# Moving two chunks of weights and one dense product behind the turning of the attention's result

## The chip, the cores and the metric

One core of one Trainium2 chip. The metric is the device time of one execution in microseconds; a time of a kernel is the median of several runs.

## The reference

Sixteen items, each with 16 image patches and 128 text tokens of width 128. One layer: an embedding of the patches, a causal linear attention whose weights come from a second-order expansion of exp (8 heads of 16), and a feed-forward layer that picks rows out of two tables of 128 x 128 rows.

```python
h = concat([tok(x), txt], axis=1)
h = h + attn(layernorm(h))             # (1 + s + s*s/2) weights, causal, divided by their sum, @ w_out
q = layernorm(h)
s, idx = top_k(einsum(q @ Wq.T + bq, keys), 8)      # per head, in two halves of 128 keys
best_s, best = top_k(s[0][:, None] + s[1][None], 8)  # 64 rows for a token: 8 heads x 8
x = gelu(einsum(q, w_down[rows])) * softmax(best_s)
h = h + einsum(x, w_up[rows])
```

## The kernel before, in words

The tokens are 18 tiles of 128: two of patches and sixteen of text, one step each. A text step does attention, search and softmax for its tile. Its 64 rows a token are then used in one of two ways.

A **gathered** tile fetches its rows: GpSimd issues one indirect DMA for each of the 64 rows of a tile (`gather`, L439). VectorE takes 64 dot products with the down halves (`dots`, L694), ScalarE does the GELU (L480) and, after VectorE's `factors` (L702), scales the up halves (`scale_up`, L488), and TensorE adds them into PSUM (`sum_up`, L1062). This goes in quarters of 16 rows.

A **dense** tile fetches nothing. It builds a 128 x 128 table of weights for every token out of one-hot rows (`one_hots` on VectorE, L801 and L802; `weights` on TensorE, L1088, in 16 chunks of 8 tokens; `copy_weights` on ScalarE, L497), multiplies the whole down table by the query in 32 slices (`products`, L1103; `gelu_dense`, L507; `weigh` on VectorE, L813) and sums the up table with the result (`sums`, L1114). The tables stream in on SP's queue in slices of 256 KB (`stream_down`, `stream_up`).

Text steps come in groups of three, one dense step and two gathered ones, five full groups; the last has the dense step only, and the rest of its dense work and of the last rows is done behind the steps. The dense work of a group's tile is spread over the two gathered steps behind it (weights and products) and the next dense step (sums); the dots and sums of the rows of the group before are spread as quarters, three to a step (two in some cases).

The order is written by hand. Every engine's `step` calls `work(place)`, and on VectorE `hots(place)` and `weighs(place)`, at eight places, and lists say how many chunks, products, GELUs and so on go at each. WEIGHTS has one list for each gathered step, read by TensorE and by ScalarE's copies; PRODUCTS is TensorE's; GELUS is ScalarE's for the second gathered step. In a gathered step:

- Place 0 lies behind the scores of the attention. On ScalarE `scale_up` of the first quarter lies between places 0 and 1.
- Place 1 on TensorE lies between the product of the attention weights with the values and the turning of the attention's result (L1180); on ScalarE it lies ahead of the copy of the turned result (L551), behind which the GELU of the second quarter stands (L480).
- Place 2 on TensorE lies behind the product with the output weights (L1182) and the `sum_up` of the first quarter, and ahead of the query's turning (L1187); on ScalarE ahead of the copy of the turned query (L557). The scores of the search (L1198) wait for that copy and for the copies of all chunks up to place 3.

```python
# TensorE, in step()
work(1)
pe.wait_ge(s_on, f + 1)
nc.tensor.transpose(B[:, 0:P], on_b[:], ident[:]).then_inc(s_onT_p, 1)
pe.wait_ge(s_onT, f + 1)
mm(B[:, P:2 * P], onT[:], wout[:], start=True, stop=True).then_inc(s_y_p, 1)
if three[0]:
    sum_up(*three[0])
work(2)
pe.wait_ge(s_q2, f + 1)
```

VectorE writes the attention's result (L886), then does one-hots of place 1 (three chunks in the first gathered step, one in the second), the factors of the second quarter (L702), the residual with the output product (L898), the layernorm, and the one-hots, dots or weighing of place 2, and then looks for the maxima of the scores (L729).

Four waits hold the dense work in order. Chunk s of the weights waits for the one-hots of s, which lie in a ring of four buffers, and, since the chunks take two PSUM banks in turn, for ScalarE's copy of chunk s - 2 (at places under 4). Product s waits for the GELU of s - 2, whose bank it takes. The weighing waits for the copies of all 16 chunks, then for its slice's GELU. On SP the loads of slices 5 to 7 wait for all 16 chunks, and that of slice s from 8 on for product s - 8.

Of the kernel before, what the change touches and what calls it, by code (L numbers as in the profile page):

```python
# [72 lines left out]
def program(nc, patches, txt, tok_w, tok_b, w_q, w_kv, w_out, wq_ffn, bq, keys, table,  # L73
            down_t, up_t, out):
    ctx = ExitStack()
    with ctx:
# [366 lines left out]
            for t in range(GATHERED_TILES):  # L443
                gather(t)

        WEIGHTS = [[2, 2, 2, 0, 1, 2, 2, 1], [2, 0, 2, 0, 0, 0, 0, 0]]

        VIA_X = range(6, 8)
        HOTS = [[2, 3, 3, 0, 2, 2, 0, 0], [3, 1, 0, 0, 0, 0, 0, 0]]
        PRODUCTS = [[0, 0, 0, 0, 0, 0, 0, 2], [0, 1, 3, 2, 10, 6, 3, 5]]  # L450
        GELUS = [0, 3, 3, 2, 10, 6, 3, 5]
        WEIGHED = [0, 0, 8, 0, 7, 6, 5, 6]
        SUM = [5, 4, 5, 0, 7, 0, 2, 9]

# [9 lines left out]
        def spread(kind, i, counts, start=0, **how):  # L464

            def at(place):
                first = start + sum(counts[:place])
                kind(i, range(first, first + counts[place]), **how)
            return at

        @block.scalar
        def _(act):
# [10 lines left out]
            def scale_up(t, q, first=0, last=CH):  # L483

                act.wait_ge(s_vals, t * QUARTERS + (q + 1))
                for k in range(q * CH + first, q * CH + last):
                    up = rows[:, k, D:2 * D]
                    ins = nc.scalar.activation(up, up, ACT.Copy, scale=vals[:, k:k + 1])  # L488
                    if k % 4 == 3:
                        ins.then_inc(s_scaled, 1)  # L490
# [10 lines left out]
            def gelu_dense(i, slices):  # L501

                for s in slices:
                    act.wait_ge(s_prod_p, i * SLICES + (s + 1))
                    if s >= GELU_BUF:
                        act.wait_ge(s_weighed, i * SLICES + (s - GELU_BUF + 1))
                    nc.scalar.activation(act_x[:, s % GELU_BUF, :], X[:, s % 2, :],  # L507
                                         ACT.Gelu_apprx_tanh).then_inc(s_gelu, 1)
# [90 lines left out]
            def gathered_step(i, j):  # L599
                f = i * GROUP + 3 + j  # L600
                front = spread(copy_weights, i, WEIGHTS[j], j * sum(WEIGHTS[0]))
                back = spread(gelu_dense, i, GELUS) if j else nothing

                def work(place):
                    front(place)
                    if j and place == 7:

                        first, each = SLICES - GELUS[7], CH // (GELUS[7] - 1)
                        for n in range(GELUS[7]):
                            gelu_dense(i, [first + n])  # L610
                            if n < GELUS[7] - 1:
                                scale_up(three[2][0], three[2][2], n * each, (n + 1) * each)
# [421 lines left out]
        def _(pe):  # L1034
# [193 lines left out]
            def gathered_step(i, j):  # L1228
                f = i * GROUP + 3 + j
                counts, start = WEIGHTS[j], j * sum(WEIGHTS[0])  # L1230
                back = spread(products, i, PRODUCTS[j], j * sum(PRODUCTS[0]))

# [81 lines left out]
```

## Time and profile before

| | us |
|---|---|
| median of 3 runs | 1075.8 |
| lowest and highest | 1074.66, 1079.23 |
| profiled execution, device time | 1072.02 |
| its span, first to last instruction | 1070.3 |

Busy shares of the span: TensorE 85%, VectorE 84%, GpSimd 72%, ScalarE 52%. The granted clock of TensorE is 0.909 on average. The engines work beside one another, so no share by itself says what sets the end: for that one reads which wait ends last at a place. In rows of the timeline the first two numbers are the start and the duration, "xN" counts merged instructions, and the brackets at the end give the idle time of the engine ahead of them and what ended it. In fp32 TensorE does each matmul as two instructions.

### The profile page before, as it was taken

To read this page: it belongs to the slowest core of one execution; us is meant where nothing else is said; L and a number is where in the kernel's file an instruction comes from. 1 tells how busy PE (TensorE), PEld (TensorE's weight loads), DVE (VectorE), ACT (ScalarE), POOL (GpSimd) and SP (SyncE) were. 2 spreads that over 40 slices of the span, in tenths; PEclk is the share of its full clock that TensorE was granted. 3 is DMA by queue.
4 is the path that set the end of the run, shared out by engine and by line. 5 is a ranking of instruction groups with operands and counts; after the bars stand their busy time and mean duration, and the time that the engine had idled before them with its cause. 6 is when DMAs were issued, how large, how long until landed. Compare 5 with 4: busy or idle time off the path is not lost.

```text
span 1070.3 us, 20950 instructions
## 1 busy us (share of the span) xinstructions
PE 908.5 (85%) x6408; PEld 706.6 (66%) x6408; DVE 895.0 (84%) x4744; ACT 556.3 (52%) x1436; POOL 767.0 (72%) x787
## 2 busy tenths in 40 slices
PE   8688757799977799988789997779997879997998
PEld 5344435578764668775559785558785557876898
DVE  2878859889879889888979888979988988878886
ACT  2104535467275557364557545556645546725783
POOL 1377777777777777777777777777777777777750
PEclk7798869799989699998889998979998979998999
DMA  2133344398745379765369764349884339876596
GB/s 99 47 107 107 104 137 124 104 301 296 246 146 163 97 248 310 238 200 159 106 211 325 248 212 155 103 149 329 262 256 153 103 102 303 295 244 197 184 367 215
DMA packets 98834, 207.46 MB, mean 194 GB/s; under 512 B 19489, under 2 KB 24354, under 8 KB 98722
## 3 DMA queue, kind: packets, MB, share of 16 engines
q0 software_dynamic: 36864, 100.71, 31.2%
q1 hardware_dynamic: 61282, 105.15, 28.7%
q8 instruction: 51, 0.84, 0.3%
q14 instruction: 61, 0.50, 0.1%
q10 hardware_dynamic: 576, 0.26, 0.1%
HBM read 204.87 MB, written 1.18 MB: 193 GB/s over the span
## 4 chain that ended last, share of the span: by engine, by line
PE 63%; DVE 16%; ACT 9%; issue 6%; POOL 4%; DMA 2%; DVEq 0%
PE X L1114 16%; PE X L1103 15%; PE ACC L1062 11%; PE A L1088 8%; PE A L1198 4%; POOL rows L439 4%; ACT rows L488 4%; DVE stage L802 3%; DVE stage L801 3%; ACT gd L497 2%; PE B L1175 2%; DVE top_i L732 2%; DMA stage<-in_down_t 2%; DVE top L729 1%; PE B L1132 1%
## 5 line engine op out<-in xcount | busy, mean ns | idle before, releaser
L439 POOL DMA_INDIRECT rows<-in_table,idx x768 | 761.8, 992 | 262.7 <-issue 231.9
L488 ACT ACTIVATE rows<-rows,vals 128x128 f32<-128x128 f32 x768 | 234.1, 392 | 11.4 <-DVE vals L702 11.4
L1103 PE MATMUL X<-q2Td,stage 128*128 128x128 f32 x1536 | 194.8, 284 | 25.4 <-ACT stage L507 18.4
L1103 PEld LDWEIGHTS X<-q2Td,stage 128*128 128x128 f32 x1536 | 184.7, 195 | 35.0 <-issue 23.0
L1088 PE MATMUL A<-stage 64*128 64x128 f32 x1344 | 121.6, 340 | 77.6 <-issue 59.5
L1114 PEld LDWEIGHTS X<-stage,gd 128*128 128x128 f32 x1536 | 174.7, 192 | 5.5 <-issue 4.8
L694 DVE CUSTOM_DVE_ANT_0 rows<-rows,qin 128x128 f32<-128x128 f32 x768 | 167.1, 287 | 13.4 <-DMA rows<-in_table,idx 13.4
L1114 PE MATMUL X<-stage,gd 128*128 128x128 f32 x1536 | 177.0, 275 | 0.5 <-DMA stage<-in_up_t 0.5
L1062 PE MATMUL ACC<-rows,ident 128*128 128x512 f32 x352 | 173.3, 633 | 0.0
L1088 PEld LDWEIGHTS A<-stage 64*128 64x128 f32 x1344 | 107.8, 239 | 95.8 <-issue 75.2
L497 ACT COPY gd<-A 128x512 f32<-128x512 f32 x168 | 89.5, 592 | 154.5 <-PE A L1088 154.2
L813 DVE TENSOR_TENSOR gd<-gd,stage 128x512 f32<-128x512 f32 x192 | 125.7, 693 | 39.8 <-ACT stage L507 28.5
L507 ACT ACTIVATE stage<-X 128x512 f32<-128x512 f32 x192 | 113.7, 595 | 72.9 <-PE X L1103 70.1
L802 DVE TENSOR_SCALAR stage<-number,scal 128x128 f32<-128x128 f32 x384 | 137.6, 359 | 0.0
L801 DVE TENSOR_SCALAR stage<-number,scal 128x128 f32<-128x128 f32 x384 | 114.4, 298 | 10.3 <-ACT scal L592 10.1
L1062 PEld LDWEIGHTS ACC<-rows,ident 128*128 128x128 f32 x352 | 68.9, 207 | 71.2 <-issue 67.8
L729 DVE MAX8 top<-A 128x8 f32<-128x128 f32 x288 | 61.1, 285 | 19.1 <-PE A L1198 19.1
L732 DVE FIND_INDEX8 top_i<-top,A 128x8 uint32<-128x128 f32 x288 | 76.9, 291 | 0.0
L1198 PE MATMUL A<-mt,q2T 128*128 128x512 f32 x144 | 66.1, 602 | 10.8 <-ACT q2T L557 10.8
L694 DVE DVE_READ_ACCUMULATOR2_ANT x<- 128x1 f32 x768 | 63.1, 82 | 0.0
L1198 PEld LDWEIGHTS A<-mt,q2T 128*128 128x128 f32 x144 | 25.9, 190 | 39.7 <-issue 25.8
L1040 PE MATMUL X<-ones_b 128*128 128x512 bf16 x186 | 47.3, 417 | 1.3 <-DVE ones_b L971 1.3
(154 smaller groups left out, 828.9 us busy)
## 6 DMA issues: line engine op xcount, KB each, us to landing
stage<-in_down_t SPq DMA_DIRECT2D x192, 256.0 KB, 4.9
stage<-in_up_t SPq DMA_DIRECT2D x192, 256.0 KB, 4.1
rows<-in_table,idx POOLq DMA_INDIRECT x768
h<-in_txt SPq DMA_DIRECT2D x16, 64.0 KB, 4.0
gd<-in_patches SPq DMA_DIRECT2D x2, 384.0 KB, 4.9
out<-res SPq DMA_DIRECT2D x10, 64.0 KB
gd<-in_wq_ffn SPq DMA_DIRECT2D x1, 512.0 KB, 5.5
gd<-in_keys SPq DMA_DIRECT2D x1, 512.0 KB, 6.2
```

The source lines that it names most:

```text
L439: nc.gpsimd.indirect_dma_start(rows[:, k, :], None, table, bass.IndirectOffsetOnAxis(ap=idx[:, j, k:k + 1], axis=0)).then_inc(s_rows[c], 16)
L488: ins = nc.scalar.activation(up, up, ACT.Copy, scale=vals[:, k:k + 1])
L507: nc.scalar.activation(act_x[:, s % GELU_BUF, :], X[:, s % 2, :], ACT.Gelu_apprx_tanh).then_inc(s_gelu, 1)
L694: last = nc.vector.tensor_tensor_reduce(rows[:, k, 0:D], rows[:, k, 0:D], qin[:, t % QIN_BUF, :], 1.0, 0.0, ALU.mult, ALU.add, x[:, k:k + 1])
L801: nc.vector.tensor_scalar(hot_i[:, buf, n, :], number[:], i_of, None, ALU.is_equal)
L802: last = nc.vector.tensor_scalar(hot_w[:, buf, n, :], number[:], j_of, w_of, ALU.is_equal, ALU.mult)
L813: nc.vector.tensor_tensor(part, part, act_x[:, s % GELU_BUF, :], ALU.mult).then_inc(s_weighed, 1)
L1062: last = mm(ACC[:], ident[:], rows[:, 4 * n:4 * n + 4, D:2 * D], start=n == 0, stop=n == NK // 4 - 1)
L1088: last = mm(weight_bank(s, h)[:, n * P:(n + 1) * P], hot_i[r, buf, n, :], hot_w[r, buf, n, :], start=True, stop=True)
L1103: last = mm(X[:, s % 2, n * P:(n + 1) * P], w[:, n, :], q2Td[:], start=True, stop=True)
L1114: last = mm(X[:, 0, 0:D], gd_j[:, s * SL + n, :], w[:, n, :], start=False, stop=s * SL + n == E - 1)
L1198: mm(A[:, a, :], q2T[:], mt[:, a // 2, (a % 2) * 512:(a % 2 + 1) * 512], start=True, stop=True).then_inc(s_sc_p, 1)
```

## The change

In the first gathered step of a group two chunks of weights (2 and 3) go from place 1 to place 2, which has four then. In the second gathered step one dense product (slice 2) goes from place 1 to place 2, which has four then, and three GELUs (slices 0 to 2) go from place 1 to place 2, which has six then. Place 1 is empty on TensorE and ScalarE in both steps. The one-hots and the weighing on VectorE stay where they are.

```diff
-        WEIGHTS = [[2, 2, 2, 0, 1, 2, 2, 1], [2, 0, 2, 0, 0, 0, 0, 0]]
+        WEIGHTS = [[2, 0, 4, 0, 1, 2, 2, 1], [2, 0, 2, 0, 0, 0, 0, 0]]
 
         VIA_X = range(6, 8)
         HOTS = [[2, 3, 3, 0, 2, 2, 0, 0], [3, 1, 0, 0, 0, 0, 0, 0]]
-        PRODUCTS = [[0, 0, 0, 0, 0, 0, 0, 2], [0, 1, 3, 2, 10, 6, 3, 5]]
-        GELUS = [0, 3, 3, 2, 10, 6, 3, 5]
+        PRODUCTS = [[0, 0, 0, 0, 0, 0, 0, 2], [0, 0, 4, 2, 10, 6, 3, 5]]
+        GELUS = [0, 0, 6, 2, 10, 6, 3, 5]
```

## Rows read from the trace of the kernel before

**Rows 1.** The chain that ended last, its last long piece: start, us, what

```profile
1038.86 28.60 PE X L1114 x256
```

**Rows 2.** GpSimd's gathers: ns min/median/max, first and last start, idle us, times

```profile
L439 POOL DMA_INDIRECT rows<-in_table,idx x768: 942/946/2161, 41.0 to 1035.6; - x192
...
  issue: 231.9, 761
```

**Rows 3.** Timeline, first gathered steps, groups 1, 3, 4, 5: eighth gather, ninth dot

```profile
141.52 0.95 POOL L439 DMA_INDIRECT rows<-in_table,idx  x1 [0.30 <-issue]
...
144.26 0.29 DVE L694 CUSTOM_DVE_ANT_0 rows<-rows,qin 128x128 f32<-128x128 f32 x1 [8.21 <-DMA rows<-in_table,idx]
...
474.47 0.94 POOL L439 DMA_INDIRECT rows<-in_table,idx  x1 [0.30 <-issue]
...
477.46 0.28 DVE L694 CUSTOM_DVE_ANT_0 rows<-rows,qin 128x128 f32<-128x128 f32 x1
...
638.88 0.99 POOL L439 DMA_INDIRECT rows<-in_table,idx  x1 [0.30 <-issue]
...
645.57 0.28 DVE L694 CUSTOM_DVE_ANT_0 rows<-rows,qin 128x128 f32<-128x128 f32 x1
...
804.58 0.94 POOL L439 DMA_INDIRECT rows<-in_table,idx  x1 [0.30 <-issue]
...
812.53 0.28 DVE L694 CUSTOM_DVE_ANT_0 rows<-rows,qin 128x128 f32<-128x128 f32 x1
```

**Rows 4.** Timeline of the fourth group's first gathered step (one of five alike)

```profile
644.75 4.78 ACT L488 ACTIVATE rows<-rows,vals 128x128 f32<-128x128 f32 x16
...
649.96 3.83 PE L1088 MATMUL A<-stage 64*128 64x128 f32 x32 [3.61 <-issue]
...
654.80 0.28 ACT L551 COPY q2T<-B 128x128 f32<-128x128 f32 x1
...
655.23 0.18 DVE L702 TENSOR_TENSOR vals<-g,wts 128x16 f32<-128x16 f32 x1 [1.59 <-ACT g L480]
...
655.47 3.60 PE L1062 MATMUL ACC<-rows,ident 128*128 128x512 f32 x8
655.67 0.29 DVE L898 TENSOR_TENSOR h<-h,B 128x128 f32<-128x128 f32 x1 [0.26 <-PE B L1182]
...
662.72 0.47 ACT L557 ACTIVATE q2T<-B,ident,tri 128x128 f32<-128x128 f32 x1
...
664.52 3.47 DVE L729 MAX8 top<-A 128x8 f32<-128x128 f32 x16 [0.36 <-PE A L1198]
```

**Rows 5.** Timeline of the fourth group's second gathered step (one of five)

```profile
704.09 1.06 ACT L507 ACTIVATE stage<-X 128x512 f32<-128x512 f32 x2
...
704.81 2.05 PE L1103 MATMUL X<-q2Td,stage 128*128 128x128 f32 x8 [3.03 <-ACT stage L507]
...
707.80 0.18 DVE L702 TENSOR_TENSOR vals<-g,wts 128x16 f32<-128x16 f32 x1 [2.52 <-ACT g L480]
...
708.29 5.38 PE L1062 MATMUL ACC<-rows,ident 128*128 128x512 f32 x8
708.54 0.29 DVE L898 TENSOR_TENSOR h<-h,B 128x128 f32<-128x128 f32 x1 [0.56 <-PE B L1182]
...
713.61 2.06 PE L1088 MATMUL A<-stage 64*128 64x128 f32 x32
...
714.81 2.05 ACT L497 COPY gd<-A 128x512 f32<-128x512 f32 x4 [7.05 <-PE A L1088]
...
718.97 1.16 PE L1103 MATMUL X<-q2Td,stage 128*128 128x128 f32 x8 [1.33 <-DMA stage<-in_down_t]
...
720.13 2.05 PE L1103 MATMUL X<-q2Td,stage 128*128 128x128 f32 x16
...
723.46 0.69 DVE L729 MAX8 top<-A 128x8 f32<-128x128 f32 x3
```

**Rows 6.** Busy time by stretch; granted clock third from the end

```profile
708.40:711.90 3.50, 3.50 (x6) 1.43 (x6) 2.98 (x17) 0.00 (x0) 2.59 (x4) 0.50 0.41 117
```

## The prediction

> **What bounds the kernel now.** I read the chain that ended last, then GpSimd's line of gathers, then the two gathered steps of the fourth group in order of time. The chain ends with TensorE's last dense group, whose sums close the program [rows 1]; it starts when the step before it is done, so time saved in the steps moves the end one for one, as long as nothing else paces them. GpSimd is what else there is: its 768 gathers run from 41.0 to 1035.6 us, and the idle time ahead of them is the 0.3 us of an issue, 761 times [rows 2]. It never waits for a buffer, so its pace is fixed, and the steps can't go faster than the rows land.
>
> How close they are to it shows where the first gathered step of a group takes the second eight rows of its middle quarter [rows 3]. In the first group VectorE waits there, and starts 1.79 us after the gather's end (142.47 to 144.26); I take that as the landing time. By it the third group could start at 477.20 and starts at 477.46: slack 0.26 us. In the fourth it is 641.66 against 645.57, slack 3.91; in the fifth 807.31 against 812.53, slack 5.22. So what the first two groups save is nearly all eaten by the gathers, and the last three can use what they save, within these slacks.
>
> **First gathered step.** TensorE does chunks 2 and 3 ahead of the turning: it waits 3.61 us for their one-hots and takes 3.83 us at the slow end of its clock [rows 4]. ScalarE's copy of the turned result starts at 654.80, the GELU of the middle quarter behind it, and VectorE waits 1.59 us for that GELU and 0.26 us for the product with the output weights: 1.85 us of wait with its own work done [rows 4]. After the change TensorE turns the result at once. ScalarE is free of its scaling at 649.53 and copies then; VectorE finds both ready, and its residual comes 1.85 us earlier. That is all VectorE can gain there: its one-hots cover the rest.
>
> TensorE now has the sum of 16 rows ahead of chunks 2 to 5. It starts 0.67 us after the copy (654.80 to 655.47): 650.2. Its length is the unknown. It takes 3.60 us in this step, right behind the chunks, and 5.38 us in the second gathered step, where the granted clock is 0.50 for most of it [rows 4, 5, 6]. Without the chunks ahead of it, it starts cold; at the low clock throughout it would be twice 3.60, 7.2 us. I take 6.0, near the 5.38 of the same work after the same idleness, and somewhat above since still less work precedes it. Then chunk 2 starts at 656.2. Banks alternate between chunks 2, 3 and 4, 5, so chunk 4 waits for the copy of chunk 2: 1.16 us a chunk (half of the 2.06 for two, with its tail) and 1.07 us a copy (a little over half of 2.05) [rows 5] give 656.2 + 1.16 + 1.07 + 1.16 + 1.07 + 1.07 = 661.7 for the last copy, which the copy of the query follows. From there to the first maximum is 664.52 - 662.72 = 1.80 [rows 4]: 663.5 against 664.52, **1.0 us earlier** (chunk 3 and copy 3 run beside 2 and 4). Bounds: with 3.60 VectorE itself decides, 664.52 - 0.36 - 1.85 = 662.3, 2.2 us earlier; with 7.2, 0.2 us later. The one-hots of chunks 6 and 7 reuse the buffers of 2 and 3, which are now read until 657.4 and 658.4. That is 5 us ahead of the maxima, and I cost it at nothing; if VectorE came to them earlier, it would wait about 1 us, still ahead of the scores.
>
> **Second gathered step.** TensorE waits 3.03 us for ScalarE's first GELU and does product 2 in 2.05 us; the third GELU stands ahead of the copy of the turned result. VectorE waits 2.52 + 0.56 = 3.08 us [rows 5]. After the change the copy takes the place of that first GELU, at 704.1, and the sum starts at 704.8 instead of 708.3. With 6.0 us for it the last two chunks start at 710.8 instead of 713.61.
>
> Then the change gives some back. The six GELUs now stand behind the copies of the last chunks, and products 2 to 5 wait for them in turn, where two products ran right behind the chunks before. From the chunks' start: 3.25 us until the copies' end (714.81 + 2.05 - 713.61); 0.53 for the first GELU (1.06 for two); three products at 1.03 and the fourth with the query's turning, 1.16 (718.97 to 720.13), 4.25 in all; then as before from 720.13 to 723.46, 3.33 [rows 5]. Sum 11.36, so the maxima start at 722.2 against 723.46: **1.3 us earlier**. GELUs of 0.53 keep up with products of 1.03, and the wait for slice 5's load (1.33 us before product 5) is gone, since that load waits for the last chunk only, which is 2.8 us earlier. Bounds: a sum of 3.60 gives 719.8, 3.7 us earlier; 7.2 gives 723.4, 0.1 us earlier. VectorE's weighing waits for the first GELU instead of the copies, inside this path.
>
> **The queues.** SP holds slice 10's load until product 2 is done, now at about 715.6 instead of 706.9; but it stands behind slices 5 to 9, which went out after the chunks' end at 715.67, so it isn't later than before. GpSimd waits for the sums, which come earlier. Nothing is added or taken away in number: the same chunks, products, GELUs and copies.
>
> **The sum.** A group gains 1.0 + 1.3 = 2.3 us. The first two have their gain cut to 0.26 by the rows' landing. Then 0.26 + 2.3 = 2.6 at the fourth group (slack 3.91), 4.9 at the fifth (slack 5.22), and the fifth's own 2.3 goes to the end uncut: 7.2 us. The profiled execution took 1072.02 us, 1070.3 of it span, and would take 1064.8. It is 3.8 us under the median of 1075.8; taken off the median: **1068.6 us**. Bounds: nothing if the sum stays at the low clock, 5.22 + 2.2 + 3.7 = 11.1 if it never falls, 1064.7.
>
> **Rivals.** (1) *The sums run cold all through.* What the turning saves is then spent by the moved sums, 7.2 us each, and the maxima start within 0.2 us of now: about 1075.5. For it: with the chunks or the product gone from the place, TensorE does only the turning and the output product in the idle stretch ahead. Against: in the second step the same sum got full speed before its end (5.38, not 7.2).
>
> (2) *The gathers pace the fifth group too.* Its slack of 5.22 us is one execution's, and the median is 3.8 us above it; if that difference comes from slower gathers, the slack is gone. Then only 0.26 and the last group's 2.3 remain: 1073.2. Against: the gap from gather to use grows by 1.3 to 3.7 us from group to group in [rows 3], so the steps are the slower ones late in the run.
>
> (3) *Slower: products 2 to 7 of the second gathered step run at the low clock.* The change opens a gap on TensorE between the last chunk and product 2, 3.25 + 0.53 - 2.06 = 1.7 us. If the clock falls in it, six products cost 1.03 us more each: 6.2 - 1.3 = 4.9 us later per second step, against 1.0 earlier per first, so 3.9 a group and 19.5 in five groups, for lateness isn't cut by the gathers: 1095. It decides at whether the gap is long enough. After an idle time of 1.33 us a product took 1.16 us, which is 2.4 GHz; after 3.03 us one took 2.05, 1.2 GHz [rows 5]; 1.7 lies nearer the former. The Trainium skill (TensorE: Matmul & The Clock Gate, section HAM oscillation — how this bites in real kernels) says that waits between bursts of matmuls send the clock back to its low level, so that every burst starts cold. By that rule this rival's time would stand, and so would the first's; the trace agrees for the long gap and not for the short one.
>
> **Chances.** My forecast 0.52 (it takes in sums of 3.6 to 6.6 us), rival (1) 0.22, rival (2) 0.18, rival (3) 0.08. A measurement of this kernel tells about 0.5%, 5.4 us, from no change; the runs shown spread over 4.6 us. The forecast lies beyond that, rivals (1) and (2) within: faster 0.52, same 0.40, slower 0.08. The range runs from the forecast's best bound, 1065, to rival (1) at 1076, and leaves rival (3) out.
>
> **What would show it.** Right: VectorE's waits for the GELU and for the output product are gone in both steps; the turning stands within 0.5 us of the attention result; the sum of the first step takes 5 to 7 us; the maxima start 1 us earlier in each step measured from the attention result; in the third group VectorE waits for rows; GpSimd's gathers end where they did, and the program some 7 us earlier. Wrong: sums of 7 us with the maxima where they were; slow products behind the last chunk; VectorE waiting for rows in the fifth group as well; or a query copy held up by the six GELUs ahead of it.

## The result and the profile after

The changed kernel takes 1071.8 us (median of 20 runs, 1067.35 to 1074.33), the kernel before 1076.34 us beside it (20 runs, 1071.12 to 1081.24): ratio 0.9954, 95% interval 0.9938 to 0.997. It is 4.5 us faster, 0.46% by the ratio: inside the stated range, a little under the 0.5% that the prediction set as a bound, and 0.63 of the gain that it forecast.

The profiled execution after took 1071.88 us (span 1070.2), the one of before 1072.02: nearly the same, since the one of before was among its shortest runs. So these two profiles side by side can't show where the 4.5 us lie (run 3 below, of middle length, says more). They show which waits went and which came.

The chain that ended last, as shares of the span by engine, in the kernel after:

```profile
POOL 55%; PE 18%; issue 18%; DVE 6%; ACT 2%; DMA 0%; POOLq 0%; DVEq 0%
```

And in the kernel before:

```profile
PE 63%; DVE 16%; ACT 9%; issue 6%; POOL 4%; DMA 2%; DVEq 0%
```

The chain no longer runs through the steps but through GpSimd's gathers. The ninth dots of groups 3 to 5 in the timeline after, which answer to [rows 3]:

```profile
481.06 0.29 DVE L694 CUSTOM_DVE_ANT_0 rows<-rows,qin 128x128 f32<-128x128 f32 x1 [2.17 <-DMA rows<-in_table,idx]
...
648.44 0.29 DVE L694 CUSTOM_DVE_ANT_0 rows<-rows,qin 128x128 f32<-128x128 f32 x1 [2.18 <-DMA rows<-in_table,idx]
...
815.79 0.29 DVE L694 CUSTOM_DVE_ANT_0 rows<-rows,qin 128x128 f32<-128x128 f32 x1 [2.24 <-DMA rows<-in_table,idx]
```

VectorE waits for rows in every group, the fourth and fifth too. The slack of 3.91 and 5.22 us in [rows 3] is gone, though the ninth dots come some 3 us later than there: the gathers are later still. They start 2.0 us later in this execution, as they do in one of the unchanged kernel (run 3), and take 5.9 us longer from there. GpSimd's line of gathers after, as [rows 2]:

```profile
L439 POOL DMA_INDIRECT rows<-in_table,idx x768: 942/946/2163, 43.0 to 1043.5; - x192
```

First to last start is 1000.5 us against 994.6. Least and middle duration are as before; some are longer. The profile page gives 767.7 us busy after and 761.8 before for the same 768 gathers. What a gather takes over the middle 0.946 us is called its hold in what follows; summed over all gathers the holds are 41.6 us after and 35.7 before. The fourth group's first gathered step after, as [rows 4], with what runs ahead of it:

```profile
641.44 3.82 PE L1088 MATMUL A<-stage 64*128 64x128 f32 x32 [1.48 <-DVE stage L802]
...
646.27 4.78 ACT L488 ACTIVATE rows<-rows,vals 128x128 f32<-128x128 f32 x16
...
650.58 0.29 DVE L886 TENSOR_TENSOR on_b<-B,rden 128x128 f32<-128x128 f32 x1
650.92 0.47 PE L1180 MATMUL B<-ident,on_b 128*128 128x128 f32 x1 [3.31 <-DVE on_b L886]
651.43 0.27 ACT L551 COPY q2T<-B 128x128 f32<-128x128 f32 x1 [0.38 <-PE B L1180]
652.34 5.12 PE L1062 MATMUL ACC<-rows,ident 128*128 128x512 f32 x8
656.25 0.16 DVE L702 TENSOR_TENSOR vals<-g,wts 128x16 f32<-128x16 f32 x1
656.33 0.28 DVE L898 TENSOR_TENSOR h<-h,B 128x128 f32<-128x128 f32 x1
...
657.39 2.06 PE L1088 MATMUL A<-stage 64*128 64x128 f32 x32
...
663.31 0.47 ACT L557 ACTIVATE q2T<-B,ident,tri 128x128 f32<-128x128 f32 x1
...
665.11 3.47 DVE L729 MAX8 top<-A 128x8 f32<-128x128 f32 x16 [0.36 <-PE A L1198]
```

The turning starts 0.05 us after the attention result, VectorE's two waits are gone, the sum takes 5.12 us. From the end of the attention result to the maxima it is 14.24 us (665.11 - 650.87) instead of 16.53. But the result itself comes later: from the start of VectorE's masking of the weights (L875) to it, 7.6 us instead of 5.34, since the ninth dot waits 2.18 us. Together 21.9 in both kernels. The granted clock (third from the end) of the chunks of place 0, in which nothing was changed, in the kernel after:

```profile
641.40:645.30 3.90, 3.86 (x33) 3.46 (x33) 3.90 (x18) 2.39 (x4) 3.29 (x3) 0.56 0.32 94
```

The same chunks in the kernel before, in two pieces of 1.16 us:

```profile
640.80:643.80 3.00, 2.32 (x32) 1.97 (x32) 3.00 (x11) 2.31 (x5) 2.39 (x3) 1.00 0.39 117
```

Before it was 2.4 GHz, after it is mostly 1.2, and TensorE idles 1.48 us ahead of them in both. The same chunks take 3.6 to 4.0 us in all five groups after; before they take 2.32 us in three groups and about 4 in groups 1 and 3. ScalarE's scaling of 4.78 us stands behind their copies and starts 4.83 us after the chunks (646.27 - 641.44) against 3.91. The fourth group's second gathered step after, as [rows 5]:

```profile
701.01 3.44 PE L1175 MATMUL B<-va,pT 128*128 128x17 f32 x16
...
705.27 0.48 PE L1180 MATMUL B<-ident,on_b 128*128 128x128 f32 x1 [0.82 <-DVE on_b L886]
...
706.69 5.25 PE L1062 MATMUL ACC<-rows,ident 128*128 128x512 f32 x8
707.02 0.16 DVE L702 TENSOR_TENSOR vals<-g,wts 128x16 f32<-128x16 f32 x1
707.11 0.28 DVE L898 TENSOR_TENSOR h<-h,B 128x128 f32<-128x128 f32 x1
...
711.87 2.06 PE L1088 MATMUL A<-stage 64*128 64x128 f32 x32
...
713.08 2.05 ACT L497 COPY gd<-A 128x512 f32<-128x512 f32 x4 [6.92 <-PE A L1088]
...
715.78 5.44 PE L1103 MATMUL X<-q2Td,stage 128*128 128x128 f32 x32 [1.85 <-ACT stage L507]
...
716.95 0.60 ACT L507 ACTIVATE stage<-X 128x512 f32<-128x512 f32 x1 [0.82 <-PE X L1103]
...
718.61 0.60 ACT L507 ACTIVATE stage<-X 128x512 f32<-128x512 f32 x1 [1.07 <-PE X L1103]
...
720.32 0.60 ACT L507 ACTIVATE stage<-X 128x512 f32<-128x512 f32 x1 [1.11 <-PE X L1103]
...
721.25 0.60 ACT L507 ACTIVATE stage<-X 128x512 f32<-128x512 f32 x1 [0.34 <-PE X L1103]
...
724.40 3.26 DVE L729 MAX8 top<-A 128x8 f32<-128x128 f32 x16
```

Here too both waits of VectorE are gone and the turning follows at once. Two things were given back. The product of attention weights and values (L1175) takes 3.44 us where it took 1.86, so that the result comes 6.55 us after the masking instead of 5.34. It is as slow in the second steps of all five groups after, and in one of five before (two in run 3). And the four products behind the last chunks take 5.44 us, not the 4.25 priced. TensorE idles 1.85 us ahead of them, and each GELU starts when its product ends: the first 1.17 us after the products' start, the next ones 1.66, 1.71 and 0.93 us later. So the second and third product were slow. The granted clock of these two stretches:

```profile
715.00:718.40 3.40, 2.62 (x17) 2.65 (x18) 2.00 (x3) 1.73 (x4) 2.79 (x3) 0.77 0.77 198
718.40:721.80 3.40, 3.40 (x24) 3.40 (x24) 1.39 (x2) 1.74 (x4) 2.49 (x4) 0.73 1.03 379
```

Each holds a part at 2.4 GHz and a part at 1.2. Result to maxima is 19.19 us against 20.05: 0.86 won, 1.21 lost ahead of it.

### The profile page after: what moved, and what is told of

Same layout as the page of the kernel before. It is cut to its first block, busy times and chain, and to the rows that moved or that the text cites. A ratio compares the mean times of both kernels' runs of the same rounds, so it can differ in the third digit from the quotient of the medians.

```text
span 1070.2 us, 20950 instructions
## 1 busy us (share of the span) xinstructions
PE 922.6 (86%) x6408; PEld 716.6 (67%) x6408; DVE 895.7 (84%) x4744; ACT 557.1 (52%) x1436; POOL 772.9 (72%) x787
## 4 chain that ended last, share of the span: by engine, by line
POOL 55%; PE 18%; issue 18%; DVE 6%; ACT 2%; DMA 0%; POOLq 0%; DVEq 0%
POOL rows L439 55%; PE X L1103 5%; PE X L1114 5%; PE ACC L1062 2%; DVE stage L802 1%; PE A L1198 1%; PE A L1088 1%; ACT gd L497 1%; DVE stage L801 1%; PE B L1175 1%; PE X L1040 1%; DVE top_i L732 1%; ACT rows L488 1%; DVE rows L694 0%; DVE top L729 0%
## 5 line engine op out<-in xcount | busy, mean ns | idle before, releaser
L439 POOL DMA_INDIRECT rows<-in_table,idx x768 | 767.7, 1000 | 264.4 <-issue 233.7
L1103 PEld LDWEIGHTS X<-q2Td,stage 128*128 128x128 f32 x1536 | 189.1, 200 | 22.9 <-issue 20.1
L694 DVE CUSTOM_DVE_ANT_0 rows<-rows,qin 128x128 f32<-128x128 f32 x768 | 167.7, 287 | 22.7 <-DMA rows<-in_table,idx 22.7
L1062 PE MATMUL ACC<-rows,ident 128*128 128x512 f32 x352 | 179.5, 652 | 0.0
L813 DVE TENSOR_TENSOR gd<-gd,stage 128x512 f32<-128x512 f32 x192 | 126.8, 693 | 49.6 <-ACT stage L507 48.8
L1088 PE MATMUL A<-stage 64*128 64x128 f32 x1344 | 112.9, 322 | 55.2 <-issue 33.9
L1088 PEld LDWEIGHTS A<-stage 64*128 64x128 f32 x1344 | 99.4, 223 | 74.0 <-issue 53.0
L1062 PEld LDWEIGHTS ACC<-rows,ident 128*128 128x128 f32 x352 | 71.4, 214 | 75.2 <-issue 71.7
```

What stands on the lines that cost most here:

```text
L439: nc.gpsimd.indirect_dma_start(rows[:, k, :], None, table, bass.IndirectOffsetOnAxis(ap=idx[:, j, k:k + 1], axis=0)).then_inc(s_rows[c], 16)
L694: last = nc.vector.tensor_tensor_reduce(rows[:, k, 0:D], rows[:, k, 0:D], qin[:, t % QIN_BUF, :], 1.0, 0.0, ALU.mult, ALU.add, x[:, k:k + 1])
L813: nc.vector.tensor_tensor(part, part, act_x[:, s % GELU_BUF, :], ALU.mult).then_inc(s_weighed, 1)
L1062: last = mm(ACC[:], ident[:], rows[:, 4 * n:4 * n + 4, D:2 * D], start=n == 0, stop=n == NK // 4 - 1)
L1088: last = mm(weight_bank(s, h)[:, n * P:(n + 1) * P], hot_i[r, buf, n, :], hot_w[r, buf, n, :], start=True, stop=True)
L1103: last = mm(X[:, s % 2, n * P:(n + 1) * P], w[:, n, :], q2Td[:], start=True, stop=True)
```

## The experiments

Three questions: which half of the change gives the gain, do the gathers take part of it, and why did they become slower.

**1. The chunks alone.** Against the kernel before:

```diff
-        WEIGHTS = [[2, 2, 2, 0, 1, 2, 2, 1], [2, 0, 2, 0, 0, 0, 0, 0]]
+        WEIGHTS = [[2, 0, 4, 0, 1, 2, 2, 1], [2, 0, 2, 0, 0, 0, 0, 0]]
```

> Only the two chunks move. Theory A (the changed profile read as it stands: the first gathered step gains its whole 2.2 us from the attention's result to the maxima, the second only 0.9 and loses 1.2 ahead of it to slow attention products): this half alone gives all of the gain, 3 to 6 us less than before, and VectorE waits for rows in the first gathered steps of most groups. Rival B (by the waits removed, 3.08 us in the second step against 1.85 in the first): this half gives less than half of the 4.5 us, under 2 us.

Measured: 1071.91 us against 1076.28, ratio 0.9968 (0.9943 to 0.9992). Gathers from 40.9 to 1041.9 us, waits for rows of 0.86 to 2.01 us in groups 2 to 5; result to maxima 14.3 us in the first step, about 20.1 in the second, where the result comes after 6.55 us in all groups. So this half alone brings the waits for rows, and the slow attention products in every group. The gain of 4.4 us is in theory A's range; the interval still admits B's.

**2. The product and the GELUs alone.** Against the kernel before:

```diff
-        PRODUCTS = [[0, 0, 0, 0, 0, 0, 0, 2], [0, 1, 3, 2, 10, 6, 3, 5]]
-        GELUS = [0, 3, 3, 2, 10, 6, 3, 5]
+        PRODUCTS = [[0, 0, 0, 0, 0, 0, 0, 2], [0, 0, 4, 2, 10, 6, 3, 5]]
+        GELUS = [0, 0, 6, 2, 10, 6, 3, 5]
```

> Only the product and the GELUs move. Theory A: within 1.5 us of before, either way; from the attention's result to the maxima of the second gathered step 19.2 us in place of 20.07, but 6.55 in place of 5.34 from the masked weights to the result. Rival B: 2.5 us or more faster.

Measured: 1072.97 us, ratio 0.9974 (0.9951 to 0.9997); gathers 41.3 to 1038.3, no wait for rows after the first group. In the second step the result comes after 5.34 us and the maxima 19.4 later: 0.6 to 0.7 us won. The 6.55 us that one theory expected here did not come; they come with the chunks. In the first step, in which this half changes nothing, result to maxima is 17.45 us in groups 2 to 5, 1 us longer, and the chunks of place 0 run slow in all of them, as after. So this half alone brings those. Neither theory's pair of gains held, and the two ratios are too near one another to rank the halves; runs 7 and 8 do that.

**3. The kernel before, once more.** Nothing edited.

> The kernel before, unchanged, for a second profile. Theory A: the profile shown was one of the fast ones; in one nearer to the median VectorE waits for rows in the first gathered steps of later groups as well, or the gathers take longer in all (first to last start over 997 us, where 994.6 were seen). Rival B: the same slack of some 5 us in the fifth group as in the profile shown, so the difference of the medians comes from elsewhere.

Measured: 1076.24 us. GpSimd's line in this execution:

```profile
L439 POOL DMA_INDIRECT rows<-in_table,idx x768: 940/946/2142, 43.0 to 1042.7; - x192
...
  PE ACC L1062: 2.7, 7
```

Gathers take 999.7 us, so theory A's second sign came; its first did not, for VectorE waits for none of them in groups 2 to 5: ninth dots start 4.54 to 7.01 us after the eighth gather's end. GpSimd itself waits for buffers seven times, 2.7 us in all. The holds are 40.4 us here, near the 41.6 of the kernel after. From the first dense step's masking to the last dense step's it is 845.9 us, in the kernel after 841.9, in the profiled execution of before 842.4. In an execution of middle length the steps of before are the slower side, and the slack of [rows 3] is one execution's. Beside this one the kernel after is 4.3 us shorter in span: 0.4 ahead of the first dense step, 2.7 in the first group and 1.3 in the other four together.

**4. A gap between the weighings.** After the change, with VectorE waiting for each weighing (L813) to be written before the next instruction:

```diff
                     nc.vector.tensor_tensor(part, part, act_x[:, s % GELU_BUF, :], ALU.mult).then_inc(s_weighed, 1)
+                    dve.wait_ge(s_weighed, i * SLICES + (s + 1))
```

> The changed kernel; VectorE waits after each weighing for that weighing's own end, so no two of them run without a gap. Theory A (a gather is held up while VectorE runs two-input instructions without a gap): the gathers of over 2.1 us go away, the time that gathers take over 0.946 us each falls from 42 us by 5 us or more, and VectorE pays some 0.1 us for each of 192 weighings, so the time stays within 4 us of the changed kernel's. Rival B (gathers are long where the table's loads fill the DMA engines): the gathers keep their lengths, the last gather starts within 2 us of where it did.

Measured: 1071.51 us, ratio 0.9956 (0.9936 to 0.9977), as without the gap. Gathers of over 2.1 us fall from 5 to 2 and those of 1.45 us or more from 20 to 5, but the sum of the holds only from 41.6 to 40.4 us: in place of few long holds there are many of 0.2 to 0.4 us. Both theories missed. Only the second group waits for rows (0.93 us), and yet a group takes 167.3 us, as in the kernel after: the first step is then 5.34 + 15.8, the second 6.55 + 19.85. The gathers need 166.0 us a group here, so it is the steps that set the pace. The edit itself slows VectorE: two weighings now lie 0.03 us apart where they overlapped by 0.08, about 0.1 us for each of 192.

**5 and 6. Fewer gathers, without and with the change.** The same edit in both; from the second tile on one row in eight is not fetched, and an old one is used in its place:

```diff
-                    for k in range(c * K, (c + 1) * K):
+                    for k in range(c * K, (c + 1) * K - (1 if t else 0)):
...
-                        dve.wait_ge(s_rows[k // K], t * (16 * K) + 16 * K)
+                        dve.wait_ge(s_rows[k // K], t * (16 * (K - 1)) + 16 * K)
```

> The kernel before, with one of eight gathers of every head left out from the second tile on; the row of that place keeps what the tile before left, so the gathered tiles' results differ. Theory C (the steps, not the gathers, set the pace of the kernel before from the second group on; the gathers only wait in its first group): a few us faster than before, 3 to 10, from the first group's wait of 8 us and from shorter stretches of the gathers. Rival D (the gathers pace it already): 15 us or more faster.

> The changed kernel with the same gathers left out. Theory C (the change's gain is cut by the gathers' pace): 9 us or more faster than the kernel before with the same left out, two times the 4.5 us and more, since each of five groups then keeps its 2.2 us of the first step, less what slow matmuls cost in the second. Rival D (the steps gain only some 4.5 us in all, the gathers cut nothing): 3 to 6 us faster than the kernel before with the same left out.

Measured: 1072.31 us without the change (10 runs, 1070.74 to 1076.53), 1061.15 with it (4 runs, 1060.07 to 1065.56). GpSimd's line with the change:

```profile
L439 POOL DMA_INDIRECT rows<-in_table,idx x680: 941/947/2157, 41.3 to 1012.6; - x170
...
  PE ACC L1062: 90.8, 16
```

GpSimd now waits for the sums, 90.8 us in all (101.2 without the change), so it paces nothing behind the first group (there VectorE still waits 7.28 us for a row). The change is then worth 11.2 us instead of 4.5, as theory C expected. Every execution of run 6 lies at least 5.2 us under every one of run 5, but run 6 has only four, and they spread over 5.5 us. By the two profiles (11.5 us apart) 2.0 of that lie ahead of the first dense step, 4.2 in the first group, 1.1 in each of the other four and 0.9 behind. The 2.0 can't be the change's: it touches nothing there, and of either kernel one profiled execution reaches that step at 86.6 us and one past 88. The second group's first gathered step with the change shows what is left where no row is late:

```profile
307.35 4.78 ACT L488 ACTIVATE rows<-rows,vals 128x128 f32<-128x128 f32 x16
...
309.70 0.48 PE L1180 MATMUL B<-ident,on_b 128*128 128x128 f32 x1 [1.00 <-DVE on_b L886]
...
312.03 0.25 ACT L551 COPY q2T<-B 128x128 f32<-128x128 f32 x1
...
312.33 0.79 PE L1182 MATMUL B<-wout,q2T 128*128 128x128 f32 x2 [2.16 <-ACT q2T L551]
...
312.92 5.40 PE L1062 MATMUL ACC<-rows,ident 128*128 128x512 f32 x8
```

TensorE turns the result at once, but ScalarE is at its scaling until 312.1, and TensorE waits 2.16 us for the copy: 15.97 us from result to maxima, not 14.25. So the 14.25 of the kernel after is no gain of 2.3 us; the late row gave ScalarE time to finish. (In groups 3 and 5 of run 6 it is 14.27 too, though no row is late: there the attention products take 3.44 us, and the result comes after 6.8 and 7.2 us.)

**7 and 8. Each half alone with fewer gathers.** The edits of runs 1 and 2, each on the kernel of run 5:

```diff
+        WEIGHTS = [[2, 0, 4, 0, 1, 2, 2, 1], [2, 0, 2, 0, 0, 0, 0, 0]]
```

> Only the two chunks move, with the same gathers left out. Theory C: most of the gain, 6 to 11 us under the kernel before with the same left out, from 2.2 us in each first step; Rival D: 2 to 4 us.

```diff
+        PRODUCTS = [[0, 0, 0, 0, 0, 0, 0, 2], [0, 0, 4, 2, 10, 6, 3, 5]]
+        GELUS = [0, 0, 6, 2, 10, 6, 3, 5]
```

> Only the product and the GELUs move, with the same gathers left out. Theory C: 0 to 5 us under the kernel before with the same left out (0.7 us from the attention's result to the maxima in each second step, taken back in part by slow sums in the first). Rival D: 2 to 4 us.

Measured: 1066.55 us for the chunks (8 runs), 5.8 under run 5 and just below the range expected; 1071.22 for the products (10 runs), 1.1 under it, as theory C expected. The halves add up to 6.9, the whole is 11.2. A part of the difference shows in run 8: its first steps take 17.4 us from result to maxima in groups 2 to 5, where run 5 takes 16.38. There the sum behind the chunks takes 4.9 us instead of 3.6. That is 4.2 us in four groups, which run 6, with 14.26 to 15.97 us, doesn't lose, and would account for nearly all of the missing 4.3; no run tests it, and four executions of run 6 leave some of the 4.3 to chance.

**9. Thinner table slices.** After the change, streams load 128 of 512 columns of each slice, over a buffer set to zero at the start; the dense tiles use zeros for the rest:

```diff
-                    sp.dma_start(wbuf(s), down_t[s, :, :]).then_inc(s_table[s % WBUF], 16)
+                    sp.dma_start(wbuf(s)[:, 0:P], down_t[s, :, 0:P]).then_inc(s_table[s % WBUF], 16)
...
+            nc.vector.memset(stage[:], 0.0)
```

> The changed kernel, whose loads of both tables bring a quarter of each slice (the first 128 of 512 columns; the rest of the buffers stays zero, set once at the start, so the dense tiles' results differ). Theory A (VectorE holds the gathers up): the time that gathers take over 0.946 us each stays within 6 us of the 42 us, the period of a group within 1 us of 167.4, first to last gather within 6 us of 1000.5. Rival B (the loads that fill the DMA engines hold them up): it falls under 30 us, and first to last gather under 990.

Measured: 1075.19 us, with the first gather at 48.8 us (6 to 8 us late, behind the zeroing). Mean DMA traffic falls from 194 to 123 GB/s, and the gathers still take 1000.0 us, with 41.3 us of holds. Groups take 165.6 to 170.1 us, so theory A's 167.4 within 1 us held for one group in four; its two other signs came. Traffic of the tables is not what lengthens the gathers.

**10. The kernel after, once more.** Nothing edited.

> The changed kernel again, for a second profile. Theory C (its gathers pace it): VectorE waits for rows in the first gathered step of three or more of the groups 2 to 5 again, and first to last gather is 997 to 1003 us. Rival D: no such waits, and the groups' period comes from the steps.

Measured: 1071.83 us; gathers 1002.4 us long, waits for rows of 2.20 to 3.47 us in groups 2 to 5. As theory C expected; the waits are no accident of one execution. The holds are 43.4 us.

**11. Shorter weighings.** After the change, each weighing takes 128 of 512 columns; the dense tiles' other columns stay unweighed:

```diff
-                    part = gd[:, s * SL * P:(s + 1) * SL * P]
-                    nc.vector.tensor_tensor(part, part, act_x[:, s % GELU_BUF, :], ALU.mult).then_inc(s_weighed, 1)
+                    part = gd[:, s * SL * P:s * SL * P + P]
+                    nc.vector.tensor_tensor(part, part, act_x[:, s % GELU_BUF, 0:P], ALU.mult).then_inc(s_weighed, 1)
```

> The changed kernel, whose VectorE weighs only the first 128 of the 512 columns of each slice (the other three quarters of the dense weights stay without the GELU's factor, so the dense tiles' results differ). Theory A (a gather is held up while VectorE runs two-input instructions without a gap): the gathers' time over 0.946 us falls from 42 to 44 us to 35 or less, the gathers of over 2.1 us among the weighing go away, and the kernel gains 4 us or more on the changed one's 1071.8. Rival B (the gathers are long for reasons of their own, at the same places in each group): the time over 0.946 us stays at 40 us or more, and the kernel, paced by its gathers, within 2 us of the changed one.

Measured: 1065.32 us (4 runs), ratio 0.9901 (0.9875 to 0.9927). GpSimd's line:

```profile
L439 POOL DMA_INDIRECT rows<-in_table,idx x768: 940/946/2132, 41.3 to 1024.0; - x192
...
  PE ACC L1062: 6.2, 10
```

With as many gathers as ever, they take 982.7 us instead of 1000.5, 6.2 of it waits for the sums. The holds fall from 41.6 to 20.3, by more than theory A asked; VectorE waits for no row after the first group. Gathers that run beside a weighing have 17.5 us of the holds in the kernel after (17.7 in run 10) and 1.4 here. So VectorE's weighing is behind some two fifths of the holds. In the kernel before that share is 12.4 us (13.7 in run 3). How they touch, in the timeline after:

```profile
752.63 0.94 POOL L439 DMA_INDIRECT rows<-in_table,idx  x1 [0.30 <-issue]
752.74 2.48 DVE L813 TENSOR_TENSOR gd<-gd,stage 128x512 f32<-128x512 f32 x4
753.88 2.16 POOL L439 DMA_INDIRECT rows<-in_table,idx  x1 [0.30 <-issue]
...
755.79 0.69 DVE L813 TENSOR_TENSOR gd<-gd,stage 128x512 f32<-128x512 f32 x1 [0.57 <-ACT stage L507]
756.34 0.96 POOL L439 DMA_INDIRECT rows<-in_table,idx  x1 [0.30 <-issue]
```

The gather that starts under four weighings without a gap takes 2.16 us and ends only after the last of them (752.74 + 2.48 = 755.22); the next one, in a gap, takes 0.96. The Trainium skill (SBUF — State Buffer, section Who interferes with whom) says that a VectorE instruction with both inputs in SBUF contends with a GpSimd instruction that reads SBUF. This trace agrees, with 2.16 us beside the weighings and 0.94 and 0.96 around them: both inputs of the weighing lie there, and the list of rows that a gather reads too. The run also takes 0.4 us off each of 192 weighings, which may shorten the steps by itself, so its 6.5 us (5.7 by the two ratios to the kernel before) are not all shown to be the gathers'. But groups 2 to 5 take 166.0 us each on the mean, and 165.9 in run 6, where the gathers were got out of the way by other means; in the kernel after it is 167.4.

## Why the prediction was right in sign and range, and where its sum was off

**Waits and turning: right.** In both steps VectorE's waits of 1.85 and 3.08 us are gone and the turning stands right behind the result.

**"Its pace is fixed": wrong, the step that failed.** Already in the kernel before GpSimd did wait for buffers; the view that [rows 2] is taken from goes on with 1.8 us of waiting, six times, for TensorE's sums:

```profile
  PE ACC L1062: 1.8, 6
```

And an engine that hardly waits has no fixed pace for that. Its instructions lengthen with what VectorE does beside them (run 11). In the two profiles after, the holds are 41.6 and 43.4 us, in the two before 35.7 and 40.4; beside the weighing 17.5 and 17.7 against 12.4 and 13.7. So the changed order makes them somewhat longer, by less than the first pair of profiles suggests. A slack read from one execution, 3.91 and 5.22 us, was then taken as what the last three groups could use. Every group waits for rows after, and the gathers, which were to end where they did, end 7.9 us later (2.0 of it by the later start). In run 3, with nothing changed, they end 7.1 us later. The term that was mis-sized is the cut by the gathers: the forecast has 11.5 uncut and 7.2 with it, 4.3; the runs have 11.2 and 4.5, so 6.7, known to a few us.

**First step: too much, and its measure was misleading.** Result to maxima was to fall by 1.0 us and fell by 2.1 to 2.3 (3.1 in the third group), its best bound; but that holds where the result comes late. Where it doesn't, it fell by 0.3 to 0.7 (15.68 to 16.05 in runs 6 and 7, against 16.38 in run 5), though the sum took 5.3 to 5.5 us, less than the 6.0 priced. The time at which ScalarE is free was taken as it stood, and moved: the chunks of place 0 run at the low clock now, and the scaling starts 0.92 us later.

**Second step: too much.** 1.3 us was forecast; result to maxima gives 0.86 in the kernel after, with a sum of 5.25 us instead of 6.0. Priced with 5.25 the step should have given about 2.0; the products took 1.2 us of it, and the attention products ahead, costed at nothing, took 1.2.

**The sum.** 2.3 us for each of five groups gave 11.5 uncut, and run 6 lies 11.2 under run 5. That agreement is partly luck: by the profiles the first group gains 4.2 and the others 1.1 each, and 2.0 of the difference stand where nothing was changed. The place of the gain was forecast wrong too. The first two groups were to keep 0.26 us and the last three 6.9. By the two profiles of each kernel the first group falls from 173.6 and 175.1 us to 172.4 and 172.5, and the other four stay about as long as they were, 167.2 and 167.7 us each on the mean before and 167.4 twice after. So that the time fell inside the range is in part luck as well.

**The rivals.** (1) fell: sums took 5.1 to 5.6 us (up to 6.3 in run 10), not 7.2. (2) came true in the main: the gathers pace every group after, and with fewer of them the change is worth 11.2 us. But in run 3 the gathers were slower and the fifth group still had slack. This rival's 1073.2 us lies nearer the result than the forecast's 1068.6. (3) came true for two products out of six in the fourth group, at 0.65 us each instead of 1.03, which is far from turning the sign. By the rule of the Trainium skill cited there (TensorE: Matmul & The Clock Gate, section HAM oscillation — how this bites in real kernels), every burst behind such a wait starts at the low clock. The trace after differs, and decides: behind 1.85 us of idleness the first product still ran at full speed and the next two did not, and behind 1.48 us the chunks of place 0 ran at full speed before and mostly at half after.

**Left open.** Why matmuls in which nothing was changed fall to the low clock: the chunks of place 0 when the product and the GELUs move (in groups 2 to 5 of runs 2 and 8) or the two chunks (in all groups of run 7, though not of run 1), the second step's attention products when the two chunks move (runs 1 and 7). Why the holds of the gathers grow in run 4 in number as they shrink in length. And how much of the lost gain is the gathers' and how much the clock's: runs 6 and 11 put some 1.4 us of a group's 167.4 on the gathers (an estimate from the means above), while run 4, with hardly a wait for rows, has the same time, though its own edit costs VectorE time. No version without left-out work was clearly faster than the changed kernel.

## What to carry to other kernels

An engine with hardly a wait isn't one with a fixed pace: look at the spread of one instruction's duration, at what the neighbour does during the long ones, and at a second execution, before a slack is spent. When work is moved out from behind a wait, ask where the low clock goes, since it may land on matmuls ahead that nobody edited. And measure a step from a point that the change can't move: from the attention result the first step gained 2.3 us, from the masking nothing.

## What was not expected of the hardware

An indirect gather of 128 rows takes 0.946 us on GpSimd beside most work and up to 2.16 us beside VectorE's weighings, products of two SBUF operands of 128x512. It is held over several such instructions if they come without a gap; and with a gap of 0.03 us after each (run 4), the sum of the holds stayed within 1.2 us of what it was.
